# First chunk of a Mamba and expert layer: row moments moved, convolutions in pairs, Silu in halves, one projection in another bank

### What is the reference?

```python
xn = _layernorm(x)
# state-space branch
rn = resid * rsqrt(mean(resid * resid, -1) + EPS) * norm_w
skip = rn @ skip_w.T
x_in = rn @ in_w.T
conv = conv_b + sum(xp[:, k:k + L, :] * conv_w[:, k] for k in range(4))
x = silu(conv)                                    # 512 channels
delta = softplus(x @ wd1.T @ wd2.T + wd2_b)
Bm, Cm = x @ wB.T, x @ wC.T                       # 16 states each
h = exp(delta[:, :, None] * A) * h + (delta * x)[:, :, None] * Bm[:, None, :]
y = einsum("ben,bn->be", h, Cm)
out = resid + ((y + x * W_D) * silu(skip)) @ out_w.T
# experts: softmax gates, the two lowest chosen, silu(x W1) * (x V1) @ W2
return x + state_space(xn) + experts(xn)
```

### What was edited?

Only the preparation of the first chunk changes, and what ST still has to do. Rows 2 to 9 of the moments come before the convolutions, rows 10 to 31 after them; the two operations that make the arguments of the square root for these rows (SU) leave ST and follow the moments. The first half of x (16 row tiles) is loaded ahead of the small weights, the second half behind them. Two channel blocks are convolved in alternation. Silu runs on two blocks at a time, and the projection wd1 starts on the first two. B and C of the first chunk are projected into bank X instead of G and stand ahead of delta's projection. The exponential of A_log follows Silu, and the small operation that loads the exponential's table follows the first fill of ups.

```diff
--- before.py
+++ after.py
@@ -133,9 +133,9 @@
 def prologue():
 
     b2 = [("B2", q, 0) for q in range(KE // 2)]
-    convs = [(k, e, 0) for e in range(KE) for k in ("CV", "CW")]
-    x2 = [("X2", 0, 0)]
-    return [("B1", 0, 0)] + b2 + convs + x2 + [("B3", 0, 0), ("B4", 0, 0), ("B4", 1, 0), ("B5", 0, 0), ("SP", 0, 0), ("SP", 1, 0), ("BN",), ("DL", 0, 0)]
+    convs = [("CV", e, 0) for e in range(0, KE, 2)]
+    return [("B1", 0, 0)] + b2 + [("BN", SUB, 10)] + convs + [("X2", 0, 0), ("B3", 0, 0), ("BN", 10, TT), ("SU",), ("B5", 0, 0), ("B4", 0, 0), ("B4", 1, 0),
+                                                              ("SP", 0, 0), ("SP", 1, 0), ("DL", 0, 0)]
 
 
 def unit(w):
@@ -176,6 +176,11 @@
 
     last = CHUNKS - 1
     return [("T4", 0, last), ("T5", 0, last)]
+
+
+def rows_bank(c):
+
+    return "X" if c == 0 else "G"
 
 
 def banks_of(piece):
@@ -193,7 +198,9 @@
         return ["X"] if piece[1] > 0 else []
     if kind == "R":
         return ["H", "V"] if 1 <= piece[1] <= TT // 2 else []
-    return {"B1": ["G"], "B3": ["G"], "B5": ["G"], "O1": ["H", "V"],
+    if kind == "B5":
+        return [rows_bank(piece[2])]
+    return {"B1": ["G"], "B3": ["G"], "O1": ["H", "V"],
             "T1": ["H"], "T2": ["V"], "T3": ["H", "G"],
             "RP": ["H", "V"], "MF": ["X"]}.get(kind, [])
 
@@ -351,6 +358,7 @@
         cvs = sem("cvs")
         cvd = sem("cvd")
         x2r = sem("x2r")
+        x2h = sem("x2h")
         dtr = sem("dtr")
         spx = sem("spx")
         dlt = sem("dlt")
@@ -420,7 +428,7 @@
 
         def wait_x2_read(eng, c):
 
-            wait_full(eng, "G", ("B5", 0, c - 2))
+            wait_full(eng, rows_bank(c - 2), ("B5", 0, c - 2))
             eng.wait_ge(xps, 2 * (c - 1))
             wait_full(eng, "H", ("O1", 0, c - 2))
             wait_full(eng, "V", ("O1", 0, c - 2))
@@ -459,7 +467,7 @@
                     load_chunk(piece[2] + 1)
                 elif kind == "B5":
                     c = piece[2]
-                    wait_taken(sp, "G", piece)
+                    wait_taken(sp, rows_bank(c), piece)
                     for k in range(2):
                         sp.dma_start(brow_d[N * c:N * (c + 1), k * CH:(k + 1) * CH], tap[N * k:N * (k + 1), 0, :]).then_inc(brow_w, 16)
                     if c == 0:
@@ -506,7 +514,7 @@
 
             load_chunk(0)
 
-            for done, loads in (
+            for at, (done, loads) in enumerate((
                 (ld_first, [(inw[:, :, :], in_wT.rearrange("(k p) e -> p k e", p=P)),
                             (cw[:, :, :], conv_w.rearrange("(k p) w -> p k w", p=P)), (cb[:, :], conv_b)]),
                 (ld_small, [(wbc[:, :, 0:N], wBCT[0].rearrange("(k p) n -> p k n", p=P)),
@@ -514,11 +522,11 @@
                             (Am[:, :, :], A_log.rearrange("(k p) n -> p k n", p=P)),
                             (wd1[:, :, :], wd1T.rearrange("(k p) r -> p k r", p=P)),
                             (wd2[:, :], wd2T), (db[:, :], wd2_b), (WD[:, :], W_D)]),
-            ):
+            )):
                 for dst, src in loads:
                     sp.dma_start(dst, src).then_inc(done, 16)
-            for t in range(0, TT, 8):
-                load_quarter(t)
+                load_quarter(16 * at)
+                load_quarter(16 * at + 8)
             for dst, src in [(wrt[:, :, :], Wr.rearrange("(k p) e -> p k e", p=P)),
                              (outw[:, :, :], out_wT.rearrange("(k p) d -> p k d", p=P)),
                              (skw[:, :, :], skip_wT.rearrange("(k p) e -> p k e", p=P)),
@@ -626,8 +634,16 @@
                     ins.then_inc(cva, 1)
                 elif kind == "X2":
                     c = piece[2]
-                    act.wait_ge(conv, KE * (c + 1))
-                    nc.scalar.activation(x2[:, c % 2, :, :], x2[:, c % 2, :, :], ACT.Silu).then_inc(x2r, 1)
+                    if c == 0:
+                        act.wait_ge(conv, 2)
+                        nc.scalar.activation(x2[:, 0, 0:2, :], x2[:, 0, 0:2, :], ACT.Silu).then_inc(x2h, 1)
+                        act.wait_ge(conv, KE)
+                        nc.scalar.activation(x2[:, 0, 2:4, :], x2[:, 0, 2:4, :], ACT.Silu).then_inc(x2r, 1)
+                        act.wait_ge(ld_small, 16 * SMALL_LOADS)
+                        nc.scalar.activation(Am[:, :, :], Am[:, :, :], ACT.Exp).then_inc(aprep, 1)
+                    else:
+                        act.wait_ge(conv, KE * (c + 1))
+                        nc.scalar.activation(x2[:, c % 2, :, :], x2[:, c % 2, :, :], ACT.Silu).then_inc(x2r, 1)
                 elif kind == "B3":
                     c = piece[2]
                     wait_full(act, "G", piece)
@@ -635,11 +651,11 @@
                         wait_full(act, "V", ("B4", 1, c - 1))
                     nc.scalar.activation(dtT[:, :], bank["G"][:, 0:CH], ACT.Copy).then_inc(free["G"], 1)
                 elif kind == "B5":
-                    c = piece[2]
-                    wait_full(act, "G", piece)
+                    c, b = piece[2], rows_bank(piece[2])
+                    wait_full(act, b, piece)
                     at_least(act, brow_w, 32 * c)
                     act.wait_ge(conv, KE * (c + 1))
-                    nc.scalar.activation(brow, bank["G"][0:2 * N, 0:CH], ACT.Copy).then_inc(free["G"], 1)
+                    nc.scalar.activation(brow, bank[b][0:2 * N, 0:CH], ACT.Copy).then_inc(free[b], 1)
                 elif kind == "B4":
                     q, c = piece[1], piece[2]
                     b = "HV"[q]
@@ -746,14 +762,10 @@
                                          scale=meta[:, j:j + 1]).then_inc(free["X"], 1)
 
             for piece in prologue():
-                if piece == ("X2", 0, 0):
-                    act.wait_ge(ld_small, 16 * SMALL_LOADS)
-                    nc.scalar.activation(Am[:, :, :], Am[:, :, :], ACT.Exp).then_inc(aprep, 1)
                 do(piece)
-                if piece == ("X2", 0, 0):
-                    nc.scalar.activation(warm[:, :], db[:, 0:1], ACT.Exp)
             act.wait_ge(wprep, 1)
             fill_ups(0)
+            nc.scalar.activation(warm[:, :], db[:, 0:1], ACT.Exp)
             for w in range(EXP_AHEAD):
                 exps(w)
             at = places_of("ACT")
@@ -939,19 +951,23 @@
                 elif kind == "B3":
                     c = piece[2]
                     wait_free(pe, "G", piece)
-                    pe.wait_ge(x2r, c + 1)
                     if c == 0:
+                        pe.wait_ge(x2h, 1)
                         pe.wait_ge(ld_small, 16 * SMALL_LOADS)
+                    else:
+                        pe.wait_ge(x2r, c + 1)
                     for k in range(KE):
+                        if c == 0 and k == 2:
+                            pe.wait_ge(x2r, 1)
                         mm = pe.matmul(bank["G"][:, 0:CH], wd1[:, k, :], x2[:, c % 2, k, :], start=(k == 0), stop=(k == KE - 1))
                     mm.then_inc(full["G"], 1)
                 elif kind == "B5":
-                    c = piece[2]
-                    wait_free(pe, "G", piece)
+                    c, b = piece[2], rows_bank(piece[2])
+                    wait_free(pe, b, piece)
                     for k in range(KE):
-                        mm = pe.matmul(bank["G"][0:2 * N, 0:CH], wbc[:, k, :], x2[:, c % 2, k, :],
+                        mm = pe.matmul(bank[b][0:2 * N, 0:CH], wbc[:, k, :], x2[:, c % 2, k, :],
                                        start=(k == 0), stop=(k == KE - 1))
-                    mm.then_inc(full["G"], 1)
+                    mm.then_inc(full[b], 1)
                 elif kind == "B4":
                     q, c = piece[1], piece[2]
                     b = "HV"[q]
@@ -1123,28 +1139,32 @@
 
             v.memset(ones, 1.0).then_inc(ones_set, 1)
 
-            def moments(g):
-                t0, t1 = GROUPS[g]
+            def moments(t0, t1):
                 for t in range(t0, t1):
-                    if g == 0:
+                    if t < SUB:
                         dve.wait_ge(ld_xch[0], 16)
-                    elif t == t0 or t % 8 == 0:
+                    elif t == SUB or t % 8 == 0:
                         dve.wait_ge(ld_x[t // 8], 16)
                     at_least(dve, bst, 2 * t - 2)
-                    v.bn_stats(st6[:, t % 2, :], xch[:, t, :] if g == 0 else xall[:, t, :]).then_inc(bst, 1)
+                    v.bn_stats(st6[:, t % 2, :], xch[:, t, :] if t < SUB else xall[:, t, :]).then_inc(bst, 1)
                     dve.wait_ge(bst, 2 * t + 1)
                     v.bn_aggr(mv[:, t, :], st6[:, t % 2, :]).then_inc(bst, 1)
 
-            def inverse_roots(g):
+            def spreads(g):
 
                 t0, t1 = GROUPS[g]
                 dve.wait_ge(bst, 2 * t1)
-                mean, var = mv[:, t0:t1, 0], mv[:, t0:t1, 1]
-                root, under, rs = (a[:, :, t0:t1] for a in (sq, ta, rs2))
+                var, under = mv[:, t0:t1, 1], ta[:, :, t0:t1]
```

(36 more changed lines are left out.)

### What did one profiled run look like?

How to read it: one execution, slowest core, us unless ns; L and a number is a source line. 1 busy time by engine, 2 the same in 40 slices (tenths; PEclk the granted TensorE clock), 3 DMA queues, 4 the chain that set the end, 5 groups by cost and what they waited for, 6 DMA issues and landing times. The chain is left out here.

```text
span 1261.3 us, 19377 instructions
## 1 busy us (share of the span) xinstructions
PE 1066.1 (85%) x5406; PEld 797.6 (63%) x5406; DVE 1153.9 (91%) x2103; ACT 1035.5 (82%) x2223; POOL 1010.4 (80%) x626
## 2 busy tenths in 40 slices
PE   4378486488899989899999999999999999988866
PEld 3267375365667666576767666676766667666655
DVE  5886788789999999999999999999999999999995
ACT  4797398589898898989888898989889898988853
POOL 1498177668898988889898988889899898988764
PEclk8686687799999999999999999999999999999987
DMA  7466822745445454555545464554545555544545
GB/s 230 142 223 213 304 93 84 234 139 151 146 128 151 134 168 133 150 145 154 141 137 148 134 164 138 148 151 134 151 136 156 146 154 151 142 136 122 152 141 180
DMA packets 87112, 195.04 MB, mean 155 GB/s; under 512 B 11184, under 2 KB 47152, under 8 KB 86928
## 3 DMA queue, kind: packets, MB, share of 16 engines
q1 hardware_dynamic: 69008, 171.18, 40.8%
q0 software_dynamic: 17712, 22.55, 11.1%
q10 hardware_dynamic: 288, 0.07, 0.0%
HBM read 171.22 MB, written 26.48 MB: 157 GB/s over the span
## 5 line engine op out<-in xcount | busy, mean ns | idle before, releaser
L795 POOL TENSOR_TENSOR part<-hb,bcr 128x1024 f32<-128x1024 f32 x256 | 618.3, 2427 | 163.1 <-DVE hb L1197 128.9
L1197 DVE TENSOR_TENSOR_SCAN hb<-aexp,carry,bps 128x256 f32<-128x256 f32 x768 | 544.2, 732 | 18.3 <-ACT aexp L561 18.3
L561 ACT ACTIVATE aexp<-delta,Am 128x256 f32<-128x256 f32 x1024 | 443.4, 501 | 7.1 <-DVE hb L1197 3.9
L896 PE MATMUL yps<-idn,part 128*128 128x128 f32 x2048 | 294.8, 285 | 79.8 <-POOL part L795 62.9
L1178 DVE TENSOR_TENSOR bps<-ups,bcr 128x512 f32<-128x512 f32 x512 | 345.1, 674 | 7.3 <-DVE hb L1197 2.9
L896 PEld LDWEIGHTS yps<-idn,part 128*128 128x128 f32 x2048 | 247.3, 146 | 154.8 <-POOL part L795 75.7
L1197 DVE TENSOR_TENSOR_SCAN hb<-aexp,bps 128x256 f32<-128x256 f32 x256 | 167.2, 673 | 14.8 <-ACT aexp L561 14.6
L1093 PE MATMUL bankX<-w,scr 128*128 x568 | 139.0, 389 | 19.1 <-ACT scr L735 18.1
L1059 PE MATMUL bankH<-w,scr 128*128 x284 | 135.6, 600 | 3.0 <-issue 2.5
L1083 PE MATMUL bankV<-v,scr 128*128 x284 | 134.3, 595 | 1.8 <-ACT xin L615 1.3
L857 POOL DMA_INDIRECT acc<-scr,idx x71 | 113.9, 1605 | 21.8 <-issue 11.1
(11 more groups left out here) (181 smaller groups left out, 1620.1 us busy)
## 6 DMA issues: line engine op xcount, KB each, us to landing
bcr<-brows SPq DMA_DIRECT2D x256, 512.0 KB, 3.9
w<-in_W SPq DMA_DIRECT2D x2, 4096.0 KB, 21.4
xch<-in_x SPq DMA_DIRECT2D x16, 256.0 KB, 4.5
w<-in_x SPq DMA_DIRECT2D x4, 1024.0 KB, 10.1
xt<-scr SPq DMA_DIRECT2D x16, 256.0 KB, 2.6
acc<-scr SPq DMA_DIRECT2D x16, 256.0 KB, 2.8
v<-in_V SPq DMA_DIRECT2D x1, 4096.0 KB, 15.7
acc<-mst POOLq DMA_DIRECT2D x15, 256.0 KB
```

What stands on the lines that cost most here:

```text
L561: nc.scalar.activation(aexp[:, w % EXP_SLOTS, i, :], delta[:, c % 2, e, :], ACT.Exp, scale=Am[:, e, n:n + 1]).then_inc(s_a, 1)
L795: nc.gpsimd.tensor_tensor(part[:, slot:slot + 2, :, :], hb[:, state:state + 2, :, :], bcr[:, row:row + 2, CH:2 * CH].unsqueeze(2).to_broad ...
L896: mm = pe.matmul(yps[:, s, i * P:(i + 1) * P], part[:, w % (2 * PART_PAIRS), i, s * P:(s + 1) * P], idn[:, :], start=(n == 0 and s == 0 an ...
L1197: v.tensor_tensor_scan(hb[:, w % STATE_SLOTS, i, :], aexp[:, w % EXP_SLOTS, i, :], bps[w % 2][:, i, :], first, ALU.mult, ALU.add).then_inc ...
```

### How fast was the old version?

| | before |
|---|---|
| median of three runs | 1262.56 us |
| profiled execution | 1263.08 us |
| its span in the trace | 1261.3 us |
| busy: PE, DVE, ACT, POOL | 1066.1, 1153.9, 1035.5, 1010.4 us |
| 0 to 38 us: busy PE, DVE, ACT, POOL | 14.27, 24.54, 18.75, 3.60 us |
| 0 to 38 us: granted clock, DMA share | 0.87, 0.71 |
| 38 to 80 us: busy PE, DVE, ACT, POOL | 22.00, 35.12, 33.33, 30.16 us |
| 300 to 1200 us: busy PE, DVE, ACT, POOL | 839.17, 869.29, 787.59, 791.74 us |

### Did it help?

Change in run time: -0.43%.

The changed kernel takes 1257.62 us (median of five runs, 1255.57 to 1258.46) against 1262.56 us before: 4.94 us or 0.43% less. The ratio is 0.9957 with a 95% interval of 0.9944 to 0.9970. The profiled execution took 1255.57 us, so it is the quickest of the five.

The account below looks back on a forecast made before the run. The scan loop's start waits for delta, held by VectorE's own order with ScalarE's path close behind; 5.2 us from delta plus 1.5 us in ST make 6.7 us, hence 1256.0 us, range 1252.0 to 1260.0 us.

Parts of the forecast that it names:

- VectorE would be ready at 33.1 us: First chunk, before the scan loop: convolutions end at 21.1 us, then twenty-two rows (11.6) and two spreads (0.4) end at 33.1 us.
- the data of the eight rows near 12 us: VectorE's 7.50 us wait ahead of the convolutions: data for eight moved rows of moments expected near 12 us, in time.
- The term behind it, 0.40 us for a convolution step: First chunk on VectorE: sixteen convolution steps, alternating between two blocks, estimated at 0.40 us each instead of 0.47.
- ScalarE's path: First chunk, Silu to delta's logarithm: Silu's second half ends near 21.8 us, the logarithm at 33.1 us.
- The mis-sized term: TensorE, first chunk: B and C, about 1.9 us, now stand between the rank projection and delta's projection.
- instead of 5.2: Start of the scan loop: delta expected to start 5.2 us sooner.
- The sum for this path: From Silu's end to the logarithm's end: 12.0 us shrinks only to about 11.3, with half the rank projection done earlier.
- The second term: ST, behind delta's start: one spread moves ahead of the loop; 1.5 us counted as gained from the stall.
- a stall of nearly 5 us: ST, beside GpSimd's 2.34 us product: a stall of nearly 5 us, of which 1.5 us was counted as gain.
- a later tensor_scalar: ST: after the spread moves ahead of the loop, a later tensor_scalar of the same routine runs into GpSimd's product instead.
- the rest of the program would shift as a whole: After the first chunk and ST: the rest, driven by events, should shift as a whole by 5.2 + 1.5 = 6.7 us.
- The feared delay of the weights: Early loads: 2 MB of x delays small or first weights and first projections by over 7 us, giving about 1266 us.

### Why was the prediction right, and which terms were off?

The main cause of the gain is an earlier start of the scan loop. Before, VectorE was the last to be ready for delta: it idled 7.50 us before the convolutions and then took thirty rows of moments between the convolutions and delta, while ScalarE had finished 2.67 us earlier. The change puts eight of these rows (8 x 0.53 us) into the idle stretch and shortens the convolutions, and delta starts at 34.02 instead of 38.27 us. With the eight rows put back behind the convolutions, and all else kept, it starts at 37.33 us and the kernel takes 1260.99 us; with the whole change it takes 1257.62 us, before it 1262.56.

The moved rows do not do it alone. In the old kernel with only these rows moved and their data loaded sooner, delta waited 1.72 us for ScalarE's logarithm, the first product another 0.72 us for the rows of B and C, and the time was 1262.27 us against 1262.70 us for the old kernel beside it, a ratio of 0.9995 (0.9985 to 1.0005). So the earlier Silu, the earlier projection of B and C and the moved rows are three queues shortened together; each sets the start once the others are short. How much of ScalarE's share comes from the alternating convolutions, from Silu in halves and from the split projection was not separated by a run.

That VectorE would be ready at 33.1 us was right: it was ready at 33.11. There was luck in it: the forecast expected the data of the eight rows near 12 us, and eight rows from there on end near 16.2 us, 1.5 us after the time at which its sum lets the convolutions start. The data came at 9.44 us, and the rows ended at 13.79. The term behind it, 0.40 us for a convolution step that alternates between two blocks, measured 0.39 us (14.66 to 20.95 us for sixteen steps, against 0.47 before).

The step that failed is ScalarE's path, forecast to end at 33.1 us; its logarithm ended at 33.94 us. The mis-sized term is the projection of B and C that now stands ahead of delta's: 1.9 us was taken from the trace before, and it took 2.74 us. The views by stretch show the clock at which it ran; the columns are the stretch, its length, the busy time and count of PE, PE's weight loads, DVE, ACT and POOL, then the granted TensorE clock, DMA share and GB/s. Before, at B and C:

```profile
29.80:31.75 1.95, 1.93 (x9) 0.80 (x8) 1.85 (x8) 1.95 (x7) 0.00 (x0) 1.00 0.00 0
```

After, from the two halves of the rank projection (wd1) on:

```profile
19.00:23.76 4.76, 4.05 (x9) 2.36 (x9) 4.59 (x17) 2.17 (x3) 0.66 (x2) 0.50 1.09 349
23.76:25.40 1.64, 1.64 (x5) 0.71 (x5) 1.54 (x7) 0.38 (x1) 0.00 (x0) 0.50 0.98 322
25.40:28.50 3.10, 3.02 (x13) 1.77 (x11) 2.90 (x13) 1.28 (x4) 0.00 (x0) 0.99 0.17 56
```

Before, B and C came after the undivided rank projection and delta's, at a granted clock of 1.00 (2.4 GHz). Now they follow the split projection, and the first four of their eight matmuls run at 0.50 (1.2 GHz). That delayed ScalarE and so delta; 4.25 us were won there instead of 5.2. But the early place was not a plain loss: with B and C put behind delta's projection, delta's projection itself met the lower clock (3.61 us, in the whole change 1.99), delta started only 0.54 us sooner, the first product then waited 1.03 us for the rows, and the kernel took 1258.71 us, a time that its runs do not set clearly apart from 1257.62.

The sum for this path had a gap besides. From Silu's end to the logarithm's end it let 12.0 us shrink to 11.3, but half a rank projection less (1.9 us) and B and C more (1.9 us) leave 12.0. Measured were 12.24 us (21.70 to 33.94). The traces show two savings that the forecast does not name: TensorE no longer waits 0.47 us for ScalarE's copy between the two projections, and ScalarE's copy of B and C, about 0.27 us of the stretch that led to the logarithm, now comes earlier. With B and C at 1.9 us the stretch would have been 11.4 us, an estimate from these rows, so the 11.3 was near for reasons that it does not give.

The second term, 1.5 us in ST (the routine that finishes the inverse roots), measured 1.09 us. The forecast spoke of a stall of nearly 5 us; the stall was 2.35 us, and nearly 5 us (44.57 to 49.52) is all of ST before the change. It was expected that the stall beside GpSimd's product would not vanish but move to a later tensor_scalar. It moved, and to an operation two places ahead of that one: the tensor_tensor that squares the inverse root took 1.65 us instead of 0.22. So the end of the product still sets the end of ST. Behind that end 2.44 us of ST were left before (47.08 to 49.52) and 1.32 us now (42.86 to 44.18); the difference is the gain.

ST also began 0.29 us after VectorE was free, waiting for the square root: the exponentials stood behind a table load that now ended after delta's sum, and pushed the root's own table load back. This wait cost nothing that the runs show: with the moments put back, and with B and C put behind delta's projection, the reciprocal began without a wait, the tensor_tensor took 2.05 us, and from the scan ahead of ST to the scan behind it passed 4.42 us, as in the whole change. With the two operations that make the root's arguments put back into ST, the stall was again 2.35 us on the second of them and the kernel took 1259.03 us.

The Trainium skill, page SBUF — State Buffer, section "Who interferes with whom", states that a VectorE instruction with two SBUF inputs contends with a GpSimd instruction that reads SBUF, and that the one that issues second blocks until the first ends. The trace agrees: the blocked tensor_tensor ended 0.08 us after the product, while the reciprocal, with one input, took 0.53 us beside the product and 0.53 us without it. The tensor_scalar that makes the root's arguments, with one input, did wait for the product before the change (2.35 us), so the number of inputs alone does not tell which operation waits.

That the rest of the program would shift as a whole was right only roughly: the lead over the kernel before was 5.34 us after ST, 4.58 us at the scan that stood at 97.85 us before, 5.37 us at 116 us, and between 5.7 and 7.8 us from 150 us on in the one profiled execution; the median gain is 4.94 us. 4.25 + 1.09 = 5.34 is the sum that took the place of 6.7. The feared delay of the weights happened where it costs nothing: the diagonal products on GpSimd, which wait for the small weights, began at 15.73 instead of 10.44 us, but the first matmul began at 8.13 us (8.19 before), and the projection that needs the small weights began at 19.07 us, as soon as Silu's first half was done at 18.97.

### What carries over to other kernels?

Before the steady loop begins, list the queues that must all be ready for its first step, with the time at which each is: the gain of shortening the last is capped by the next. Here that was 2.67 us for VectorE against ScalarE, and behind that stood the landing of B and C's rows. Take a matmul's duration from a trace only together with the clock it ran at: B and C took 1.91 us at a granted clock of 1.00 and 2.62 to 3.60 us where they met the lower one, and when they were moved away, the projection in their place paid. And when an operation is moved away from a conflict, look at which operation then stands beside the other engine: the wait may move on rather than go.

### What did the runs show of the hardware that was not expected?

The granted clock in the first chunk differs from one execution to the next and moves work by most of a microsecond. The program alone does not fix it: the whole change and the kernel with B and C behind delta's projection have the same instructions up to there, yet the first half of the rank projection took 2.05 us in the one and 1.10 us in the other. The same eight matmuls of B and C took 2.74 us in the whole change, 2.62 us with the two operations of the root's arguments put back into ST, and 3.60 us with the moments put back, where the first half of the rank projection had run at 1.00 and the second half, after a pause of 2.03 us, at 0.50. The stretches of that run, columns as above:

```profile
18.50:19.70 1.20, 1.10 (x4) 0.68 (x4) 1.20 (x4) 0.00 (x0) 0.86 (x1) 1.00 1.09 372
21.70:23.80 2.10, 2.10 (x5) 1.27 (x6) 1.96 (x9) 1.50 (x2) 0.24 (x1) 0.50 1.08 357
23.70:27.30 3.60, 3.60 (x10) 1.31 (x9) 3.36 (x15) 0.38 (x1) 0.00 (x0) 0.52 0.58 190
```

The clock may also be why the profiled execution of the change is 2.05 us quicker than its median; only this one execution of it was profiled. Just before the router's logits are read, TensorE is the last to finish, before:

```profile
122.00:130.00 8.00, 7.91 (x37) 7.11 (x36) 3.94 (x7) 4.16 (x11) 5.31 (x5) 0.50 0.92 291
```

and after:

```profile
116.00:123.00 7.00, 6.49 (x41) 6.01 (x40) 4.44 (x8) 4.58 (x12) 5.96 (x5) 0.74 0.96 279
```

VectorE waits there 3.36 us before and 1.41 us in this execution, which raises its lead by 1.95 us; in the profiled executions of the four other kernels the wait was 3.35 or 3.36 us. So it is probably no part of the gain in the median.

Between ST and 116 us the lead of the four other kernels shrinks by 0.6 to 0.9 us, while that of the whole change does not. The clock stands beside this too. The projection of the second chunk's delta took 1.89 us before and in the whole change, at a granted clock of 1.00, and 2.92 to 3.47 us in the four others, where the clock was 0.50 for a part or nearly all of it. Before, and with B and C behind delta's projection:

```profile
93.82 1.03 PE L962 MATMUL bankH<-dtT,wd 128*128 128x256 f32 x4
94.69 1.03 PE L962 MATMUL bankV<-dtT,wd 128*128 128x256 f32 x4
```

```profile
88.81 1.76 PE L978 MATMUL bankH<-dtT,wd 128*128 128x256 f32 x4
90.36 1.92 PE L978 MATMUL bankV<-dtT,wd 128*128 128x256 f32 x4
```

Behind it, at the scan that stands at 97.85 us before, three of the four have lost 1.7 us of lead and the whole change 0.8 us; by 116 us the whole change has it back and the others have a part. No run separates the clock from the kernels here, so that it is the cause stays open.
